# Softmax-weighted graph aggregation with layer norm: base rows first, live edge rows corrected at the end

### Which function is being tuned?

```python
# x (2048, 512) f32, adj (2048, 2048) f32 of 0 and 1, 10000 index pairs below 1500, 8 heads of 64
sub, obj = rel_pair_index[:, 0], rel_pair_index[:, 1]
q = (x[sub] @ Wq.T + bq).reshape(-1, 8, 64)
k = (x[obj] @ Wk.T + bk).reshape(-1, 8, 64)
att = ((q * k).sum(-1) / np.sqrt(64)).T
scores = jnp.zeros((8, n, n)).at[:, sub, obj].set(att)
scores = jnp.where((1.0 - adj).astype(bool)[None], -jnp.inf, scores)
scores = scores.at[:, di, di].set(1e-07)           # di = arange(n)
attn = softmax(scores, axis=2)
y = x + (attn.sum(axis=0) / 8) @ x
out = (y - mean(y)) / sqrt(var(y) + 1e-5)          # per row
```

### What does the change do?

Each tile's row counts are now computed as it goes (VectorE adds the two halves of the mask, TensorE counts the rest with 8 small matmuls). The row weights of all 16 tiles are computed as if no edge were live, so each tile is scaled, added, normalised and stored when its product ends. The raw products are also stored in a DRAM array with count and diagonal flag. At the end the up to 128 edge slots gather their raw product row and x rows; one matmul with the slot-to-slot match matrix sums what belongs to a row, one more sums the corrections, and the corrected rows are normalised and scattered over the output by an indirect DMA. An empty slot recomputes the row of its own number. Rows of the transposed one-hots over all 16 tiles, `row_table`, `gather_back` and the 32 correction matmuls are gone. The mask ring has 6 tiles where there were 3 or 4. Pairs are laid out over 128 partitions (79 indirect DMAs in place of 80).

```diff
+            def save(t):
+                sp.wait_ge(sem.raw_marked, t + 1)
+                sp.wait_ge(sem.raw_copied, t + 1)
+                sp.dma_start(prod_rows[t * P:(t + 1) * P, :], stage[:, t % 2, :]).then_inc(raw_saved[t % 2], 16)
+            def store(t):
+                sp.wait_ge(sem.y_done, t + 1)
+                sp.dma_start(out[t * P:(t + 1) * P, :], xs[:, t, :]).then_inc(sem.out_done, 16)
...
+            # GpSimd, after the 79 reads of adj
+            slot_rows(0)                                   # x[sub], x[obj] of the slots
+            gp.wait_ge(sem.raw_saved0, 16 * T // 2)
+            gp.wait_ge(sem.raw_saved1, 16 * T // 2)
+            gp.wait_ge(sem.masks_made, ROUND_MASKS + T - FIRST)
+            gather(prow, prod_rows, 0, one.rows_in)
+            count = live_edges(gp)
+            gp.wait_ge(sem.out_done, 16 * T)
+            gp.wait_ge(one.y_norm, 1)
+            scatter(one.y_out)
+            gp.wait_ge(one.y_out, 16)
-            column_sum(0, range(0, 2))
...
+            # ScalarE
+            for t in range(FIRST, T - 1):
+                scale_x(t)
+                keep_raw(t)
+                deviation(t)
+                normalise(t)
+            turned_sub(one, 0)
+            turned_obj(one, 0)
+            query_rows(one, 0)
+            scale_x(T - 1)
+            keep_raw(T - 1)
+            deviation(T - 1)
+            normalise(T - 1)
+            edge_exps(one, 0)
+            fix_x(one, 0, 1)
+            fix_deviation(one, 0)
...
+            # VectorE
+            def halves(t):
...
+                v.tensor_tensor(cs[:, t % 2, :], src[:, 0:N // 2], src[:, N // 2:N], ALU.add).then_inc(sem.halves, 1)
+            for t in range(4, 12):
+                y_row(t)
+                y_stats(t)
+                mask(t + 4)
+                halves(t + 3)
+                y_scale(t)
...
+            y_row(13)
+            y_stats(13)
+            y_scale(13)
+            lot_scan(4)
+            lot_ranks(4)
+            slot_ids(one, 0)
+            y_row(14)
+            y_stats(14)
...
+            edge_scores(one, 0)
+            pair_max(one, 0)
...
+            centre(one, 0, mx[:, :])
+            y_row(15)
+            y_stats(15)
+            y_scale(15)
+            kept_exps(one, 0)
...
+            row_shares(one, 0, e2)
...
+            edge_rows(one, 0)
+            x_share(one, 0)
+            fixed_rows(one, 0, e0[:, :])
...
+            # TensorE: (tile, k) before which a step stands
+                (7, 10): [lambda: prefix(1)], (7, 12): [lambda: counts(8)],
...
+                (10, 10): [lambda: prefix(2)], (10, 12): [lambda: counts(11)],
...
+                (13, 4): [lambda: prefix(3)], (13, 8): [lambda: counts(14)],
+                (13, 14): [lambda: compact(one, 0, LOTS[3])],
+                (14, 2): [lambda: counts(15)],
+                (15, 0): [lambda: prefix(4)], (15, 6): [lambda: compact(one, 0, LOTS[4])],
+                (15, 12): [fast_ids],
...
+            fast_scores()
+            fast_rows()
+            fast_sums()
+            fast_corr()
```

More of the change, by code:

```diff
@@ L70, in graph_attention_norm @@
[L70 to L75, removed]
@@ new lines, in graph_attention_norm @@
+            counts counts_copied counts_kept base_den base_weight base_shift base_ready
+            x_scaled y_sum stats aggr std shift y_done""")
+        one = sems("one_", """onehot_made onehot_used slots slots_copied slot_ids slot_empty slot_index slot_sub slot_key
+            x_sub x_obj sub_turned obj_turned sub_turned_sbuf obj_turned_sbuf
+            q_done k_done q_sbuf qk_product att id_rows same_row other_row same_key flag_max keep
+            att_rows_a att_rows_b masked score_max edge_max centred exps kept_exps row_sums
+            rows_in den_parts den inverse shares share_sums coef cx corr
+            w_col d_terms d_col xd based y y_stats y_aggr y_std y_shift y_norm y_out""")
@@ L170, in graph_attention_norm @@
[L170 to L180, removed]
+        ex = sb("ex", [P, EX], f32)
@@ new lines, in graph_attention_norm @@
+        cen = sb("cen", [P, 3 * HEADS], f32)
+        zc = sb("zc", [P, 1], f32)
+        rden = sb("rden", [P, HEADS], f32)
+        rinv = sb("rinv", [P, HEADS], f32)
+        sums = sb("sums", [P, 3], f32)
+        cf = sb("cf", [P, 1], f32)
+        wf = sb("wf", [P, 1], f32)
+        dt_ = sb("dt_", [P, 1], f32)
+        df = sb("df", [P, 1], f32)
+        fstats = sb("fstats", [P, 6], f32)
+        fmv = sb("fmv", [P, 2], f32)
+        fsd = sb("fsd", [P, 1], f32)
+        frs = sb("frs", [P, 1], f32)
@@ L181, in part, with part_of @@
+        fsh = sb("fsh", [P, 1], f32)
+        keep = ex[:, 3 * HEADS:EX]
+        late = nc.alloc_sbuf_tensor_at("late", [P, 2 * N], f32, offset=blocks_at)
+        used = [0]
+        def part_of(space, *dims):
             size = 1
@@ L193, in graph_attention_norm @@
[L193 to L200, removed]
+        masked = part_of(late, HEADS, P)
+        pen = part_of(late, P)
+        same = part_of(late, P)
+        smat = part_of(late, P)
+        shares = part_of(late, 3, HEADS)
+        prow = part_of(late, RW)
@@ L222, in graph_attention_norm, with count_bank, set_of @@
         main = pb("main", [P, 4, H])
         e0, e1, e2, e3 = [pb(f"e{i}", [P, H]) for i in range(4)]
[L224 to L229, removed]
+        def count_bank(n):
+            return [e2, e3][n % 2]
+        def set_of(t):
+            return [t0 <= t < t1 for t0, t1 in COUNT_SETS].index(True)
         block = ctx.enter_context(nc.Block())
@@ new lines, in _ @@
+            store(0)
+            store(1)
+            save(4)
+            load(12)
+            store(2)
+            store(3)
+            save(5)
+            load(13)
+            store(4)
+            save(6)
+            load(14)
+            store(5)
+            save(7)
+            load(15)
+            store(6)
+            save(8)
+            store(7)
+            save(9)
+            sp.wait_ge(sem.masks_made, ROUND_MASKS + T - FIRST)
+            sp.dma_start(brow[:, 0, :], bq.rearrange("(a n) -> a n", a=1)).then_inc(sem.biases_in, 16)
@@ L345, in _, with gather @@
-            for t in POOL_ROWS:
-                gp.wait_ge(sem.shift, 1 + [t < t1 for _, t1 in GROUPS].index(True))
-                g.tensor_scalar(xs[:, t, :], xs[:, t, :], rs[:, t:t + 1], sh[:, t:t + 1], ALU.mult, ALU.add).then_inc(sem.y_done_pool, 1)
+                                     bass.IndirectOffsetOnAxis(idx[:, c:c + 1].bitcast(u32), 0)).then_inc(adj_lot[lot], 16)
+            def gather(rows, table, column, done):
+                g.indirect_dma_start(rows, None, table, bass.IndirectOffsetOnAxis(ids_i[:, column:column + 1].bitcast(u32), 0)).then_inc(done, 16)
@@ new lines, in scatter, with slot_rows @@
+            def scatter(done):
+                g.indirect_dma_start(out, bass.IndirectOffsetOnAxis(ids_i[:, 0:1].bitcast(u32), 0), yfix, None).then_inc(done, 16)
+            def slot_rows(r):
+                gp.wait_ge(one.slot_index, 2 * r + 2)
+                in_loop(gp, r)
+                gather(xsub[:, :], x, 0, one.x_sub)
+                gather(xobj[:, :], x, 1, one.x_obj)
+            slot_rows(0)
+            gp.wait_ge(sem.raw_saved0, 16 * T // 2)
+            gp.wait_ge(sem.raw_saved1, 16 * T // 2)
@@ new lines, in _ @@
+            gp.wait_ge(sem.masks_made, ROUND_MASKS + T - FIRST)
[5 more added lines that the diff above has]
+            gp.wait_ge(one.y_out, 16)
+            with gp.If(count > P):
+                with gp.Fori(0, NT) as t:
+                    slot_rows(t + 1)
+                with gp.Fori(0, NT) as c:
+                    gp.wait_ge(gsum.column_loaded, 2 * c + 2)
+                    in_loop(gp, c)
+                    gather(prow, prod_rows, 0, gsum.rows_in)
+                with gp.Fori(0, NT) as c:
+                    gp.wait_ge(gout.column_loaded, 4 * c + 4)
+                    in_loop(gp, c)
+                    gather(prow, prod_rows, 0, gout.rows_in)
+                    gather(xsub[:, :], x, 0, gout.x_sub)
+                    for part, (r0, r1) in enumerate(NT_PARTS):
+                        with gp.Fori(r0, r1) as r:
+                            gp.wait_ge(gout.rows_loaded, (3 * NT) * c + 3 * r + 3)
+                            in_loop(gp, r)
+                            gather(xobj[:, :], x, 1, x_obj_part[part])
+                    gp.wait_ge(one.y_norm, c + 2)
+                    in_loop(gp, c)
+                    scatter(one.y_out)
+                gp.wait_ge(one.y_out, 16 * NT + 16)
@@ L440, in _, with edge_exps @@
[L440 to L445 removed]
+                act.wait_ge(s.slot_key, 3 * r + 3)
+                copy(q_sb, e0[:, :], ACT.Copy, scale=qscale[:, 0:1]).then_inc(s.q_sbuf, 1)
+            def edge_exps(s, r):
+                act.wait_ge(s.centred, 3 * r + 3)
+                copy(ex[:, 0:3 * HEADS], cen[:, :], ACT.Exp).then_inc(s.exps, 1)
@@ new lines, in fix_x, with fix_deviation @@
```

(216 more changed lines are left out.)

1069 lines of the change are left out of this document (435 added, 634 removed).

### What does the profiler show before the change?

How to read it: one execution, slowest core, us unless ns; L and a number is a source line. 1 busy time by engine, 2 the same in 40 slices (tenths; PEclk the granted TensorE clock), 3 DMA queues, 4 the chain that set the end, 5 groups by cost and what they waited for, 6 DMA issues and landing times.

```text
span 216.7 us, 2207 instructions
## 1 busy us (share of the span) xinstructions
PE 164.2 (76%) x787; PEld 124.3 (57%) x787; DVE 152.1 (70%) x227; ACT 46.3 (21%) x71; POOL 158.5 (73%) x134
## 2 busy tenths in 40 slices
PE   6896999269999789910773792399992999899930
PEld 2584888147888568800651671257452987688820
DVE  5565862699999399600894860439997669999992
ACT  3323232200110101100000010001110045979551
POOL 6788878788878878887887888708999202999532
PEclk9999999958999979975599589559998799999995
DMA  5999988146129975150050326003000000002377
GB/s 151 306 295 314 320 228 341 7 138 216 42 18 354 359 242 194 16 183 1 1 194 1 102 93 194 3 0 103 2 3 0 0 3 0 3 0 87 141 275 273
DMA packets 16132, 28.20 MB, mean 130 GB/s; under 512 B 3575, under 2 KB 9332, under 8 KB 14582
## 3 DMA queue, kind: packets, MB, share of 16 engines
q1 hardware_dynamic: 13254, 27.35, 37.9%
q0 software_dynamic: 2720, 0.66, 4.3%
q10 hardware_dynamic: 144, 0.01, 0.0%
HBM read 23.73 MB, written 4.19 MB: 129 GB/s over the span
## 4 chain that ended last, share of the span: by engine, by line
POOL 54%; issue 16%; DVE 14%; PE 9%; DMA 2%; ACT 1%; POOLq 1%; DVEq 0%
POOL adjv L295 49%; DVE a L716 3%; PE main L899 3%; POOL xs L344 3%; PE main L900 3%; PE e L950 2%; POOL xs L341 2%; DMA adjv<-adj,idx 1%; DMA ed_in<-edges 1%; ACT prod L391 1%; DVE xs L703 1%; DVE onehot_t L545 1%; DVE subt L537 1%; PE e L940 1%; DVE att L556 1%
## 5 line engine op out<-in xcount | busy, mean ns | idle before, releaser
L295 POOL DMA_INDIRECT adjv<-adj,idx x80 | 107.8, 1348 | 25.4 <-issue 24.1
L899 PE MATMUL main<-xh,m 128*128 128x512 f32 x224 | 96.1, 429 | 7.4 <-DVE m L483 4.5
L900 PE MATMUL main<-xl,m 128*128 128x512 f32 x224 | 92.9, 415 | 0.0
L899 PEld LDWEIGHTS main<-xh,m 128*128 128x128 f32 x224 | 45.7, 204 | 20.0 <-issue 5.8
L900 PEld LDWEIGHTS main<-xl,m 128*128 128x128 f32 x224 | 45.9, 205 | 9.7 <-issue 0.2
L489 DVE TENSOR_REDUCE cs<-m 128x128 bf16<-128x2048 f32 x11 | 41.2, 3746 | 0.0
L359 ACT ACTIVATE prod<-main 128x512 f32<-128x512 f32 x12 | 7.2, 600 | 112.1 <-PE main L900 112.1
L496 DVE SCALAR_TENSOR_TENSOR live<-adjv,distinct 125x20 f32<-125x20 f32 (+1 forms) x5 | 1.7, 331 | 29.9 <-DMA adjv<-adj,idx 29.9
L911 PE MATMUL e<-tot,before 125*125 125x1 bf16 x5 | 1.2, 246 | 27.9 <-DVE tot L500 27.9
L483 DVE TENSOR_SCALAR m<-a 128x2048 fp32r<-128x2048 f32 x11 | 14.4, 1307 | 6.8 <-DMA a<-adj_blocks 3.4
L911 PEld LDWEIGHTS e<-tot,before 125*125 125x125 bf16 x5 | 0.8, 162 | 30.0 <-DVE tot L500 30.0
(11 more groups left out here) (159 smaller groups left out, 194.4 us busy)
## 6 DMA issues: line engine op xcount, KB each, us to landing
a<-adj_blocks SPq DMA_DIRECT2D x12, 1024.0 KB, 5.0
out<-xs SPq DMA_DIRECT2D x16, 256.0 KB, 2.1
xs<-x SPq DMA_DIRECT2D x5, 512.0 KB, 10.9
a<-adj_blocks SPq DMA_DIRECT2D x5, 512.0 KB, 11.0
xs<-x SPq DMA_DIRECT2D x6, 256.0 KB, 5.8
a<-adj_blocks SPq DMA_DIRECT2D x6, 256.0 KB, 5.9
adjv<-adj,idx POOLq DMA_INDIRECT x80, 3.9
w<-wq_t SPq DMA_DIRECT2D x1, 1024.0 KB, 5.8
```

The costliest lines, as they stand in the source:

```text
L295: g.indirect_dma_start(adjv[:, c:c + 1], None, flat, bass.IndirectOffsetOnAxis(idx[:, c:c + 1].bitcast(u32), 0)).then_inc(adj_lot[[c < end ...
L899: mm(main[:, t % 4, :], mask, xh[:, k, :], start=(k == 0), stop=False)
L900: last = mm(main[:, t % 4, :], mask, xl[:, k, :], start=False, stop=(k == T - 1))
```

### How fast was the old version?

| what | value |
|---|---|
| time, median of 3 runs | 219.09 us (218.59 to 220.41) |
| profiled execution | span 216.7 us |
| TensorE busy | 164.2 us (76%) |
| VectorE busy | 152.1 us (70%) |
| GpSimd busy | 158.5 us (73%) |
| ScalarE busy | 46.3 us (21%) |
| HBM read, written | 23.73 MB, 4.19 MB |

### What happened to the run time?

| what | before | after |
|---|---|---|
| time, median of four runs | 219.15 us (218.59 to 220.41) | 221.74 us (220.68 to 223.90) |
| span of the profiled execution | 216.7 us | 222.2 us |
| VectorE busy | 152.1 us | 113.5 us |
| GpSimd busy | 158.5 us | 95.1 us |
| HBM written | 4.19 MB | 8.67 MB |

What follows compares the result with a forecast made beforehand. GpSimd's adjacency reads were taken to bound the kernel up to about 137 us. Slot numbers at 147 us, exponential at 174, scatter done at 188, plus 2.4 us to device time and 5 us of waits gave 195 us, between 186 and 210.

Steps and rivals of the forecast that it cites:

- the products run on while the reads come in: TensorE's tile products continue during GpSimd's adjacency reads, about 8 us a tile; twelve after tiles 0 to 3 end near 148 us.
- freed of its long column sums: VectorE, without its long column sums, should keep up with the products; no size given.
- the 147 us: Slot numbers come at about 147 us, near the old 145.6 us, since they still need the last adjacency read.
- hold each other up: TensorE, VectorE and ScalarE, coupled by two staging buffers and one DMA queue: 12 us a tile, about 235 us; slower, chance 0.07.
- the reduced clock: In the case against, products take 12 us a tile as at the reduced clock, ending near 195 us.
- The change leaves this series as it is: GpSimd's adjacency reads stay as they were, 79 for 80, with the last one landing at 137.4 us before.
- 27 us were forecast: Slot numbers to exponential: 23 us without the old pieces between, plus 4 us for tile 15's normalisation on ScalarE, reaching 174 us.
- 10 us were forecast: Exponential to scatter: sums and shares 4 us, then correction matmul, add and normalisation 6 us.
- about 4 us were allotted from the scatter on: The final scatter takes about 4 us, judged by the gathers' trip of 6.4 us for two, reaching 188 us.
- small waits between engines: An allowance of 5 us for small waits between engines in the new final chain.
- from span to device time: Device time lies 2.4 us above the span of the profiled execution.

### Why was the prediction wrong?

**The measured outcome and its cause.** The kernel became 1.3% slower (median 221.74 us against 219.15). In the profiled executions the change took 23.7 us from what follows the slot numbers (the row numbers of the live edges, with which the final chain starts) and delayed these numbers by 29.2 us, which makes 5.5 us more. The delay comes from a loop through three engines and one DMA queue: ScalarE's copy of a tile's raw product into a staging buffer, VectorE's row sum and behind it the mask of a later tile, SyncE's adjacency load into the buffer from which this mask was made, behind it in SyncE's program the store of the raw product of the tile before, and the next copy, which needs the buffer that this store empties. With two staging buffers a turn took 12.2 us a tile. A third buffer alone, with the same bytes and the same order, brought the kernel from 221.74 to 195.35 us, and moving the raw stores forward in SyncE's order alone brought it to 200.12 us.

**The step that failed.** The prediction said that "the products run on while the reads come in", about 8 us a tile, so that the last would end near 148 us (its own terms, tiles 0 to 3 ready near 50 us and twelve tiles of 8 us, give 146) and the slot numbers come at about 147 us. They came at 174.8 us. It had summed what each engine has to do for a tile, and found VectorE "freed of its long column sums"; it had not followed the waits around. Each engine was indeed free enough: with a third buffer a tile took 8.7 us and the slot numbers came at 147.0 us. What was missing is the order in SyncE's program: a store that could go 0.7 us after its copy stood behind a load that waited for a mask, which VectorE makes only behind the next tile's row sum. The reason given for the 147 us was another, that the slot numbers need the last adjacency read. That read started at 120.3 us with a third buffer, and the slot numbers hung on the products even there, so that this number was met is partly luck.

**The other side that was named.** That the engines "hold each other up" through two staging buffers and one DMA queue in order, at 12 us a tile, was given as the strongest case against, with 235 us and a chance of 0.07. The mechanism and the pace, 12.2 us, were right. The reason given for the pace, the reduced clock, was not. At the clock's lower level (granted share 0.50, from 106.0 to 108.4 us of the kernel before) the matmuls start 0.43 us apart, so 32 of them would take 13.7 us. What set the pace after the change was the loop: the copies waited 44.7 us for the stores of earlier tiles, and TensorE stood idle for 17.6 of the 80 us from 60 to 140 us; the granted clock of 0.83 to 0.94 in those four stretches of 20 us came with the idle time, and was 1.00 from 80 to 160 us with a third buffer. The price was too high because the loop holds only from tile 4 to about tile 10: the copies of tiles 10 to 14 followed each other at 143.8, 150.1, 158.1, 166.9 and 171.4 us, once the last adjacency load, issued at 135.0 us, was out of the way. So the final chain began at 175 and not at 195 us, though it then took 47.4 us and not 40. Its chance was too low: the loop stands in SyncE's program and can be found by following one buffer around.

**The reads.** "The change leaves this series as it is" was wrong: from 80 reads on 125 partitions to 79 on 128, one read fell from 1.21 to 0.95 us, and the last started at 115.6 us in place of 134.7 us. With the reads put back on 125 partitions they took 1.21 us again and the kernel, in one run, 221.5 us. With the loop in place the faster reads left no gain that this run could show.

**The chain behind the slot numbers.** From there to the exponential 27 us were forecast and 28.1 us measured (174.81 to 202.93), of them 1.28 us for a table load on ScalarE that the forecast had not named; it stands between the square root of tile 15's normalisation and the exponential, where the old kernel had none (its only load behind the slot numbers started at 192.12 us, behind its exponential). The Trainium skill, "ScalarE: Activation LUTs", section "What ACT_TABLE_LOAD costs", gives about 1283 ns for the instruction; the trace agrees with 1.28 us, and a second one before the last square root (206.97 us) lay off the chain. From the exponential to the scatter 10 us were forecast and 9.2 us measured (202.93 to 212.15). Only the end was mis-sized: about 4 us were allotted from the scatter on, and it took 10.1 us (212.15 to 222.2). Of this 6.85 us are a DRAIN instruction of GpSimd behind the scatter's landing, which the forecast did not have. Leaving out GpSimd's untaken branch did not shorten the end (196.36 against 195.35 us); why the DRAIN takes so long is open.

**The size.** 195 us was forecast; the same change with one more staging buffer measured 195.35 us. That agreement is in part luck: the sum has errors of both signs. In the profiled execution with the third buffer the steps were 147.0 us to the slot numbers, 26.2 to the exponential (27 forecast), 9.2 to the scatter (10), 10.1 to the end (4) and 1.7 from span to device time (2.4), together 194.2 us; the end, 6 us too short, is balanced by the 5 us put in for small waits between engines. It says only that the steps other than the loop and the end were about right.

### What carries over to other kernels?

When a pipeline gets a new store of a staging buffer, follow one buffer around: who frees it, behind what does that stand in its queue's program, and does that in turn wait for the step that needs the buffer. A store that frees a buffer belongs ahead of the loads that wait for later work, or there must be buffers enough for the loop's whole length (here 12 us a turn, against 8.7 us that a tile needs). In the profile this loop looked so: no engine full, and one wait in nearly every tile on ScalarE, VectorE and TensorE (9, 9 and 10 times). Making faster what lies outside the loop, as the adjacency reads here, brought nothing to be seen.

### What did the runs show of the hardware?

- An indirect DMA of one element for each of 125 partitions occupied GpSimd for 1.21 us, of 128 partitions for 0.95 us, in the median, with 0.30 us between two of either. Over 79 reads that is 20 us, and only the number of partitions differed.
- A store of 0.25 MB issued behind 1 MB and 0.25 MB of the same issuing engine landed after 8.1 us, and the median of all 16 such stores was 6.8 us; in the kernel with the store moved before the load the median was 4.0 us. The Trainium skill, "DMA: Bandwidth & Descriptors", section "Queues, rings and completion order", says that on each DMA engine the descriptors of a queue are consumed in ring order; the two numbers agree with that.
- After a scatter of 128 rows as its last DMA, which landed 2.7 to 2.8 us after its issue, GpSimd spent 6.84 to 6.85 us in a DRAIN instruction at the program's end in five traces, so that the span ended 9.0 to 9.1 us after the scatter had left GpSimd. In a sixth, with the 79 reads before it on 125 partitions, the DRAIN took 1.94 us. In the kernel before, with reads on 125 partitions too and plain output stores from SyncE as its last work, it took 2.99 us, 1.1 of them beside its last tensor instruction, and ended before these stores had landed. What sets its length is open.
